# Three edits to a 41-stage audio tower kernel: the close of every block, the head groups and norm statistics of a random-feature attention, and the number formats of an integer softmax

## The chip, the core and the metric

The kernel runs on one core of a Trainium2 chip. A core has five engines with queues of their own: PE (TensorE, matrix multiplication), DVE (VectorE) and ACT (ScalarE) for elementwise work, POOL (GpSimd), and SP (SyncE), which here only issues DMAs. Engines wait for each other by semaphores that the kernel names. The metric is the time of one execution on the device in microseconds (us), the median of the runs; less is better.

## The reference

Four layers of an audio tower on 32 sequences, of which 87 tokens each are kept (2784 tokens of 192 features). Two pieces matter here. The first is the attention of layer 0 with random features ("performer"), 12 heads of 16 columns, 64 features per head:

```python
h = _layernorm(x, ln1_g, ln1_b)
qkv = h.reshape(B, N, H, Dh).transpose(0, 2, 1, 3)
u = jnp.einsum('bhnd,md->bhnm', xn, proj)
# stab: maximum of u per token (query) or head (key); features: exp(u - diag - stab) + EPS
...
x = x + attn
h2 = _layernorm(x, ln2_g, ln2_b)
```

The second is the softmax of layer 2, whose scores are quantized to integers between -128 and 127 steps:

```python
x_int = x / scale
x_int = x_int - jnp.max(x_int, axis=-1, keepdims=True)
n = 30.0
x0_int = jnp.floor(-0.6931 / scale)
x_int = jnp.maximum(x_int, n * x0_int)
q = jnp.floor(x_int / x0_int)
r = x_int - x0_int * q
...
z = r * (r + b_int) + c_int
exp_int = jnp.maximum(jnp.floor(z * jnp.exp2(n - q)), 0.0)
...
ratio = jnp.round(exp_sum / jnp.maximum(exp_int, 1.0))
```

## The kernel before

**Stages.** The program is a list of 41 numbered stages; a number stands ahead of each name in the profile (`9_l0f_mlp`, `29_log_int`). Each stage is one block: every engine has its own instruction list for it, written by hand in the order in which it runs, and no scheduler moves anything. At a block's end stands a barrier of all engines, so a stage ends when its last engine does. As part of that close POOL runs a drain. When more than 100 semaphores have been used since the last time, the next stage's opening first clears them (L104 and L105, a second barrier); before the change this falls after stages 9, 25, 35 and 41.

**Expert stages.** Four stages run a mixture of experts: 9 and 40 over 51 tiles of tokens, 25 and 36 over 29. POOL fetches each tile with an indirect DMA (L818) and stores its result with another (L822), so these four blocks have 102, 102, 58 and 58 indirect DMAs. POOL's own close comes last in them, since it waits for the last store.

**Performer (stage 2, `performer_stage`, L1055).** 32 batches of 87 tokens. Per batch, PE turns the normed tokens (`p_turn`, L1154, two blocks of 96 columns, that is six heads each), multiplies them with `perf_proj` to get `p_u`, the 64 features of the 12 heads (L1164), turns the maxima (L1172, L1176) and the features (L1184), and forms contexts and outputs (L1192 to L1206). `perf_proj` is block diagonal: 96 rows for six heads, 384 columns. The matmul of the first half is issued twice and eight times in batch 4 (`again`): work without a result, for the sake of TensorE's clock. DVE takes the maximum of `p_u` per head (L1317), subtracts it (L1326) and does ten more steps per batch; every eighth batch it also norms the next eight (`prepare`, L1303 to L1305) or sums their squares (L1311). `Y`, the normed tokens, lies with tokens on 87 partitions. Each finished batch goes out to DRAM (L1135); after every eight the tokens come back as tiles of 128 into `l0a_x` (L1139), the last tile by itself (L1142). The norm of stage 3 computes 22 `bn_stats` of these tiles (L166), and then mean, variance and the normed tiles (L200).

```python
again = 4 if b == 4 else 1
for k in HALVES * again * [0] + [1]:
    ins = t.matmul(p_u[:, k, 0:HH * M], yT[b % 2][:, k, :], proj[:].rearrange("p h m -> p (h m)"),
                   start=True, stop=True)
```

**Integer softmax (stage 29, `log_int_stage`, L2969).** 16 units of two batches. The scores of a unit lie in PSUM as 17 chunks of 87 keys on 128 partitions (1479 elements). DVE finds the 17 maxima in PSUM (L3110, L3112, `find_top`), ACT turns the scores to int32 `raw` (L3057) and the maxima to steps (L3059), DVE clips the maxima (L3116, L3118), forms `x`, the clipped score less the maximum (L3121), and bounds it (L3124). ACT computes the quotient `quo` (L3068), DVE the remainder `rem` (L3136), ACT the power of two and the polynomial (L3082, L3084, L3086), DVE their product `e` (L3147), its sums (L3159, L3161), ACT a first guess of the reciprocal (L3099, L3101), DVE a Newton step (L3128, L3130) and the ratio (L3141), whose rounding gives the weights (L3092, L3152, L3154). PE turns the weights and multiplies them with V; ACT copies the turned weights out (`wT`, L3075, L3076), DVE stores the result (L3165). DVE's order in a pass `j`: store, `take_off_top`, Newton of the unit before, remainder, division of the unit before, `find_top` of the next unit, `e`, weights of the unit before, sums.

## Time and profile before

| | us |
|---|---|
| runs | 2592.27, 2597.72, 2598.04 (median 2597.72) |
| the profiled execution, its own time | 2600.14 |
| its span in the profile | 2598.4 |
| busy in the span: PE, DVE, ACT, POOL | 1668.8, 1465.6, 1103.4, 333.9 |
| mean granted clock of TensorE, share of full | 0.782 |
| stage 2, performer: first work to last of its DMAs | 69.4 to 356.3 |
| stage 3, norm | 356.6 to 384.6 |
| stage 29, integer softmax | 1510.5 to 1814.3 |
| expert stages 9, 25, 36, 40, first work to last of DVE | 561.1 to 690.6, 1255.5 to 1399.6, 2069.4 to 2214.6, 2309.3 to 2554.0 |

A barrier stands between stages, so the span is the sum of the stages and the gaps between them, and each stage has its own bound.

### The profile page before, as it was taken

The page shows a single profiled execution, that of the slowest core. Times are in us where ns is not written, and L with a number is a line of the kernel's source. Part 1 is how long each engine was busy: PE and PEld are TensorE (multiplying, and loading weights), DVE is VectorE, ACT ScalarE, POOL GpSimd, SP SyncE. Part 2 cuts the span into 40 slices and gives each one's busy share as a digit, 9 for nine tenths or more (in the row PEclk, how much of TensorE's full clock was granted, in tenths as well). Part 3 has the DMA queues.
Part 4 walks back from the last instruction along what each step waited for, and adds up shares of the span by engine and source line. Part 5 has one row for each costly group of instructions (what it writes and reads, how often), then busy time and mean ns, then how long its engine had stood idle before and what let it go on. Part 6 is the DMA issues. An engine that isn't in the chain of part 4 may idle for free. (4 is left out here: it accounts for less than half of the span.)

```text
span 2598.4 us, 36214 instructions
## 1 busy us (share of the span) xinstructions
PE 1668.8 (64%) x11716; PEld 1376.1 (53%) x11716; DVE 1465.6 (56%) x2836; ACT 1103.4 (42%) x2234; POOL 333.9 (13%) x409
## 2 busy tenths in 40 slices
PE   3688859758513677565695923322497199459993
PEld 2366748647402334354695522322387199359992
DVE  6587942441277899768223569998714411443223
ACT  4466743312234687652121438886332155312220
POOL 0000000027400000000331000000000142024430
PEclk9677959979855788776798956655599599779996
DMA  3200010215400000003573000000002264437763
GB/s 82 61 16 16 21 25 1 78 54 161 152 12 2 7 5 5 1 2 110 167 215 121 6 6 5 5 4 1 8 4 87 82 185 143 131 118 223 221 209 133
DMA packets 135519, 187.18 MB, mean 72 GB/s; under 512 B 49408, under 2 KB 110275, under 8 KB 135219
## 3 DMA queue, kind: packets, MB, share of 16 engines
q1 hardware_dynamic: 117431, 148.14, 18.4%
q0 software_dynamic: 15360, 35.05, 4.8%
q10 hardware_dynamic: 2556, 1.77, 0.3%
q8 instruction: 98, 1.61, 0.2%
q14 instruction: 74, 0.61, 0.1%
HBM read 148.35 MB, written 32.96 MB: 70 GB/s over the span
## 5 line engine op out<-in xcount | busy, mean ns | idle before, releaser
L955 DVE TENSOR_TENSOR 40_l3f_mlp_hidden<-40_l3f_mlp_gate,40_l3f_mlp_first 128x512 f32<-128x512 f32 x51 | 35.0, 687 | 173.1 <-ACT 40_l3f_mlp_gate L933 106.0
L2436 PE MATMUL 14_pla_line<-14_pla_low,ident 128*128 128x435 f32 x96 | 67.5, 869 | 62.0 <-ACT 14_pla_low L2484 62.0
L2636 PE MATMUL 29_log_int_turned<-identb,29_log_int_ratio 128*87 128x128 bf16 x272 | 32.7, 315 | 107.3 <-DVE 29_log_int_ratio L3154 107.3
L848 PE MATMUL 40_l3f_mlp_first<-40_l3f_mlp_xT,40_l3f_mlp_w 128*128 128x128 f32 x816 | 101.1, 278 | 0.0
L1164 PE MATMUL 2_performer_p_u<-perf_proj,2_performer_yT 96*87 96x384 f32 x204 | 93.2, 606 | 8.2 <-DVE 2_performer_arg L1326 7.0
L848 PEld LDWEIGHTS 40_l3f_mlp_first<-40_l3f_mlp_xT,40_l3f_mlp_w 128*128 128x128 f32 x816 | 96.9, 195 | 0.0
L2636 PEld LDWEIGHTS 29_log_int_turned<-identb,29_log_int_ratio 128*87 128x87 bf16 x272 | 29.2, 193 | 108.9 <-DVE 29_log_int_ratio L3154 108.9
L969 DVE TENSOR_TENSOR 36_l3a_mlp_y<-36_l3a_mlp_second,l3a_experts_b_rows 128x192 f32<-128x192 f32 x29 | 10.4, 357 | 132.3 <-issue 102.2
L2647 PE MATMUL 29_log_int_p_out<-l2a_vb,29_log_int_wT 87*87 87x16 bf16 x384 | 30.9, 222 | 83.6 <-ACT 29_log_int_wT L3076 83.6
L971 DVE TENSOR_SCALAR 9_l0f_mlp_y<-9_l0f_mlp_second,l0f_routing_weight 128x192 f32<-128x192 f32 x51 | 21.3, 418 | 107.7 <-DMA l0f_results<-9_l0f_mlp_y,l0f_routing_put 83.1
L862 PE MATMUL 40_l3f_mlp_second<-l3f_experts_w,40_l3f_mlp_hidden 128*128 x408 | 79.9, 339 | 0.0
L933 ACT ACTIVATE 40_l3f_mlp_gate<-40_l3f_mlp_first 128x512 f32<-128x512 f32 x51 | 30.5, 597 | 114.8 <-PE 40_l3f_mlp_first L853 114.8
L955 DVE TENSOR_TENSOR 25_l1f_mlp_hidden<-25_l1f_mlp_gate,25_l1f_mlp_first 128x512 f32<-128x512 f32 x29 | 19.9, 687 | 99.1 <-ACT 25_l1f_mlp_gate L933 99.1
L2647 PEld LDWEIGHTS 29_log_int_p_out<-l2a_vb,29_log_int_wT 87*87 87x87 bf16 x384 | 29.4, 191 | 86.1 <-ACT 29_log_int_wT L3076 86.1
L2464 ACT ACTIVATE l1a_p<-14_pla_f,l1a_recip 128x87 int16<-128x87 f32 x272 | 71.7, 354 | 7.2 <-DVE l1a_recip L2555 7.2
L929 ACT ACTIVATE 36_l3a_mlp_hidden<-36_l3a_mlp_first,l3a_experts_b_cols 128x128 f32<-128x128 f32 x174 | 48.1, 375 | 60.3 <-PE 36_l3a_mlp_first L853 60.3
L896 ACT ACT_TABLE_LOAD x4 | 5.1, 1283 | 158.4 <-PEq L589 124.0
L2436 PEld LDWEIGHTS 14_pla_line<-14_pla_low,ident 128*128 128x128 f32 x96 | 26.3, 290 | 86.3 <-ACT 14_pla_low L2484 64.1
L862 PEld LDWEIGHTS 40_l3f_mlp_second<-l3f_experts_w,40_l3f_mlp_hidden 128*128 128x128 f32 x408 | 64.9, 189 | 6.4 <-issue 0.3
L822 POOL DMA_INDIRECT l3f_results<-40_l3f_mlp_y,l3f_routing_put x51 | 49.7, 974 | 131.7 <-DVE 40_l3f_mlp_y L971 131.7
L862 PE MATMUL 36_l3a_mlp_second<-l3a_experts_w,36_l3a_mlp_hidden 128*128 x348 | 64.3, 335 | 0.5 <-ACT 36_l3a_mlp_hidden L929 0.3
L886 PE MATMUL 9_l0f_mlp_first<-9_l0f_mlp_xT,9_l0f_mlp_w 96*128 96x128 f32 (+1 forms) x408 | 57.9, 287 | 2.9 <-ACT 9_l0f_mlp_xT L911 1.9
(898 smaller groups left out, 5183.3 us busy)
## 6 DMA issues: line engine op xcount, KB each, us to landing
40_l3f_mlp_w<-in_L_ffn_w_dram SPq DMA_DIRECT2D x51, 768.0 KB
25_l1f_mlp_w<-in_L_ffn_w_dram SPq DMA_DIRECT2D x29, 768.0 KB, 4.6
36_l3a_mlp_w<-in_L_attn_W_dram SPq DMA_DIRECT2D x29, 576.0 KB, 3.9
9_l0f_mlp_w<-in_L_ffn_down_w_dram SPq DMA_DIRECT2D x102, 96.0 KB
l3a_experts_w<-in_L_attn_W_dram SPq DMA_DIRECT2D x8, 576.0 KB, 8.8
14_pla_blocks<-l1a_qkb SPq DMA_DIRECT2D x192, 5.4 KB, 1.8
l1f_experts_w<-in_L_ffn_w_dram SPq DMA_DIRECT2D x8, 384.0 KB, 6.4
29_log_int_blocks<-l2a_qkb SPq DMA_DIRECT2D x192, 5.4 KB, 1.8
```

What stands on the lines that cost most here:

```text
L822: nc.gpsimd.indirect_dma_start(route.results, to(i), y[i % NY][:], None).then_inc(put[i % NY], 16)
L848: nc.tensor.matmul(to(t + a * PAIRS), of[:, t + a * PAIRS, :], at[:, 0, :], start=(t == 0), stop=True, skip_group_check=True)
L862: ins = nc.tensor.matmul(second[j % 2][:, 0:D], hidden[j % 2][:, t, :], ex.w2[:, ds(expert[j], 1), t, :].rearrange("p a w -> p (a w)"), st ...
L886: ins = nc.tensor.matmul(first[j % 2][a][:, t // 4, t % 4, :], w1[j % NW][0:n, k, cols:cols + 128], xT[j % 2][0:n, k, :], start=(k == 0), ...
L929: ins = nc.scalar.activation(out[:, t], src[:, t // PAIRS, t % PAIRS, :], func, bias=ex.b1_cols[:, ds(e, 1), t])
L933: nc.scalar.activation(out[:], src[:, 0, 0:HT, :], func).then_inc(done, 1)
L955: v.tensor_tensor(hidden[j % 2][:], gate[j % 2][:], first[j % 2][1][:, 0, 0:HT, :], ALU.mult).then_inc(hidden_done, 1)
L1164: ins = t.matmul(p_u[:, k, 0:HH * M], yT[b % 2][:, k, :], proj[:].rearrange("p h m -> p (h m)"), start=True, stop=True)
L2436: nc.tensor.matmul(to_w[:, n], kit.ident[:], of_w[:, n], start=start, stop=stop)
L2464: ins = a(P[:, j, n, :], f[j % 2][:, n * NT:(n + 1) * NT], ACT.Copy, scale=recip[:, j, n:n + 1])
L2636: ins = nc.tensor.transpose(turned[:, n // 8, (n % 8) * 128:(n % 8 + 1) * 128], w[:, n * NT:(n + 1) * NT], kit.identb[:])
L2647: ins = nc.tensor.matmul(p_out[:, s // 2, at:upto], wT[:, s, h * NT:(h + 1) * NT], VB[:, 2 * unit + s // 2, at:upto], start=True, stop=True)
```

## The change

**The close of blocks.** Every block (29 places in the code) is opened with `no_gpsimd_drain=True`: POOL's drain at the end of a block goes. In the built program the other engines then issue their drain and the semaphore update that reports it as two instructions where it was one. Because the performer uses five more semaphores, the clearing of semaphores falls elsewhere: after stages 8, 19, 29 and 38 (before: 9, 25, 35 and 41).

**Performer.** `yT` and `perf_proj` have 128 rows: a block of `Y` has eight heads, and the second block overlaps the first (columns 64 to 191). The first matmul gives heads 0 to 7 in 512 columns, the second heads 8 to 11 in 256. `p_u` lies contiguous. The `bn_stats` of stage 3 are taken in the performer: `take_stats` in passes 15, 23 and 31 and after the last one, for 5, 5, 6 and 5 tiles, and one for the last tile; each waits for the reload of its tiles, which now has a semaphore of its own (`part[q]`). Stage 3 gets the statistics given.

**Integer softmax.** `raw`, `quo` are int16 and `score`, `x`, `rem` bf16, laid out with keys outermost and 18 chunks innermost (1566 elements; the 18th is padding). ACT reads the scores first, DVE clips them into `score`, and the maximum comes from halving: 87 keys to 44 to 22, then one reduction. `x` is `score` less the maximum. `power` and `z` are read from the new layout with a stride and written in the old one, and from there all is as before. POOL also clears `raw` ahead of the first DMA. ACT's order changes: the scores of the next unit right behind the quotient, the rounding of the ratio ahead of the copies of `wT`.

```diff
-        block = ctx.enter_context(nc.Block())
+        block = ctx.enter_context(nc.Block(no_gpsimd_drain=True))
...
-            for h in range(HEADS // 2):
+            for h in range(EIGHT):
...
-            yT = several("yT", [KP, HALVES, NT], 2)
+            yT = several("yT", [TP, HALVES, NT], 2)
...
-            u_of = p_u[:, :, 0:HH * M].rearrange("t k (h m) -> t k h m", h=HH)
+            u_of = p_u[:].rearrange("t k w -> t (k w)")[:, 0:HEADS * M].rearrange("t (h m) -> t h m", h=HEADS)
...
+            part = [kit.sem(ctx, f"part{q}") for q in range(NB // PREP)]
+            upto = [0] + [min((q + 1) * PREP * NT // TP, TN - 1) for q in range(NB // PREP)]
...
-                        upto = min((b + 1) * NT // TP, TN - 1)
-                        sp.dma_start(X2[:, done:upto, :], rows[done * TP:upto * TP].rearrange("(i p) d -> p i d", p=TP))\
-                            .then_inc(loaded, 16)
-                        done = upto
+                        q = b // PREP
+                        a, z = upto[q:q + 2]
+                        sp.dma_start(X2[:, a:z, :], rows[a * TP:z * TP].rearrange("(i p) d -> p i d", p=TP))\
+                            .then_inc(part[q], 16)
+                sp.wait_ge(made, 12)
                 sp.dma_start(X2[0:LAST, TN - 1, :], rows[(TN - 1) * TP:TOKENS]).then_inc(loaded, 16)
-                sp.wait_ge(loaded, 16 * (2 + NB // PREP + 1))
+                sp.wait_ge(loaded, 16 * 3)
+                for sem in part:
+                    sp.wait_ge(sem, 16)
...
-                        ins = t.transpose(p_turn[:, k * NT:(k + 1) * NT], Y[:, b, k * KP:(k + 1) * KP],
+                        ins = t.transpose(p_turn[:, k * NT:(k + 1) * NT], Y[:, b, k * 64:k * 64 + TP],
...
                     again = 4 if b == 4 else 1
-                    for k in HALVES * again * [0] + [1]:
-                        ins = t.matmul(p_u[:, k, 0:HH * M], yT[b % 2][:, k, :], proj[:].rearrange("p h m -> p (h m)"),
-                                       start=True, stop=True)
+                    for k, h in HALVES * again * [(0, 0)] + [(1, EIGHT // 2)]:
+                        ins = t.matmul(p_u[:, k, 0:(EIGHT - h) * M], yT[b % 2][:, k, :],
+                                       proj[:, h:EIGHT, :].rearrange("p h m -> p (h m)"), start=True, stop=True)
                     ins.then_inc(u_done, 1)
...
-                    v.tensor_reduce(rmax[b % 2][:].rearrange("t (k h) -> t k h", k=2), u_of, AX.X,
-                                    ALU.max).then_inc(rmax_ready, 1)
+                    v.tensor_reduce(rmax[b % 2][:], u_of, AX.X, ALU.max).then_inc(rmax_ready, 1)
...
+                def take_stats(q):
+                    dve.wait_ge(part[q], 16)
+                    for i in range(*upto[q:q + 2]):
+                        v.bn_stats(stats[:, i, :], X2[:, i, :]).then_inc(stats_done, 1)
...
+                    q = (b - 7) // PREP - 1
+                    if b % PREP == 7 and q >= 0:
+                        take_stats(q)
+                take_stats(NB // PREP - 1)
+                dve.wait_ge(loaded, 16 * 3)
+                v.bn_stats(stats[:, TN - 1, :], X2[:, TN - 1, :]).then_inc(stats_done, 1)
+                dve.wait_ge(stats_done, TN)
...
-        norm_stage(kit, X2, TP, dst_t=XT, g=gb[:, 0, :], b=gb[:, 1, :], after=[arrived], doubled=doubled)
+        norm_stage(kit, X2, TP, dst_t=XT, g=gb[:, 0, :], b=gb[:, 1, :], stats=stats, after=[arrived], doubled=doubled)
...
-        x, rem, e, near, guess = (kit.sb(ctx, n, [128, UW]) for n in ("x", "rem", "e", "near", "guess"))
-        raw, quo, power = (kit.sb(ctx, n, [128, UW], I32) for n in ("raw", "quo", "power"))
+        z, e, near, guess = (kit.sb(ctx, n, [128, UW]) for n in ("z", "e", "near", "guess"))
+        power = kit.sb(ctx, "power", [128, UW], I32)
+        raw, quo = (kit.sb(ctx, n, [128, NT, EVEN_CHUNKS], I16) for n in ("raw", "quo"))
+        score, x, rem = (kit.sb(ctx, n, [128, NT, EVEN_CHUNKS], BF16) for n in ("score", "x", "rem"))
+        half, quarter = (kit.sb(ctx, n, [128, w, EVEN_CHUNKS], BF16) for n, w in (("half", 44), ("quarter", 22)))
...
+            nc.gpsimd.memset(raw[:], 0.0).then_inc(made, 1)
 
         @block.sync
         def _(sp):
-            sp.wait_ge(made, 5)
+            sp.wait_ge(made, 6)
...
+                wide, rest = in_banks(ps)
+                a(raw[:, :, 0:15].rearrange("r k (c n) -> r c n k", c=3), wide.rearrange("r c (n k) -> r c n k", k=NT),
+                  ACT.Copy, scale=s_qk)
+                a(raw[:, :, 15:CHUNKS].rearrange("r k n -> r n k"), by_chunk(rest), ACT.Copy,
+                  scale=s_qk).then_inc(raw_ready, 1)
...
-                    a(quo[:], x[:], ACT.Copy, scale=inv_x0).then_inc(quo_ready, 1)
+                    a(quo[:], x[:], ACT.Identity, bias=to_floor, scale=inv_x0).then_inc(quo_ready, 1)
+                if j + 1 < U:
+                    take(j + 1)
...
+                    a(by_chunk(power[:]), by_key(quo), ACT.Identity, bias=bias[:, 1:2], scale=-2.0 ** 23).then_inc(power_ready, 1)
+                    act.wait_ge(rem_ready, j + 1)
+                    a(by_chunk(z[:]), by_key(rem), ACT.Square, bias=half_b).then_inc(squared, 1)
...
             def find_top(j):
-                wide, rest = in_banks(ps)
-                dve.wait_ge(scores_done, j + 1)
-                v.tensor_reduce(top[:, 0:15].rearrange("r (c n) -> r c n", c=3),
-                                wide.rearrange("r c (n k) -> r c n k", k=NT), AX.X, ALU.max).then_inc(top_found, 1)
-                v.tensor_reduce(top[:, 15:CHUNKS], by_chunk(rest), AX.X, ALU.max).then_inc(top_found, 1)
+                dve.wait_ge(raw_ready, j + 1)
+                v.tensor_scalar(score[:], raw[:], -128.0, 127.0, ALU.max, ALU.min).then_inc(clipped, 1)
+                dve.wait_ge(clipped, j + 1)
+                v.tensor_tensor(half[:], score[:, 0:44, :], score[:, NT - 44:NT, :], ALU.max).then_inc(halved, 1)
+                dve.wait_ge(halved, j + 1)
+                v.tensor_tensor(quarter[:], half[:, 0:22, :], half[:, 22:44, :], ALU.max).then_inc(quartered, 1)
+                dve.wait_ge(quartered, j + 1)
+                v.tensor_reduce(top[:], quarter[:].rearrange("r k n -> r n k"), AX.X, ALU.max).then_inc(top_ready, 1)
 
             def take_off_top(j):
-                dve.wait_ge(top_rounded, j + 1)
-                v.tensor_scalar(top[:], top[:], MAGIC - 128.0, MAGIC + 127.0, ALU.max, ALU.min).then_inc(top_cut, 1)
-                dve.wait_ge(top_cut, j + 1)
-                v.tensor_scalar(top[:], top[:], -MAGIC, lift, ALU.add, ALU.subtract).then_inc(top_ready, 1)
                 dve.wait_ge(top_ready, j + 1)
-                dve.wait_ge(raw_ready, j + 1)
-                v.scalar_tensor_tensor(by_chunk(x[:]), by_chunk(raw[:]), -128.0, across(top[:], 2, NT), ALU.max,
-                                       ALU.subtract).then_inc(less_ready, 1)
+                v.tensor_tensor(x[:], score[:], across(top[:], 1, NT), ALU.subtract).then_inc(less_ready, 1)
                 dve.wait_ge(less_ready, j + 1)
-                v.tensor_scalar(x[:], x[:], lift, x_min, ALU.min, ALU.max).then_inc(xs_ready, 1)
+                v.tensor_scalar(x[:], x[:], x_min, None, ALU.max).then_inc(xs_ready, 1)
...
-                v.tensor_tensor(e[:], rem[:], power[:].bitcast(F32), ALU.mult).then_inc(e_ready, 1)
+                v.tensor_tensor(e[:], z[:], power[:].bitcast(F32), ALU.mult).then_inc(e_ready, 1)
```

One batch of the performer on PE, before. `p_turn` is the turned block of tokens, `p_u` the features, `p_top` the turned maxima, `p_qT` the turned features:

```order
L1154 MATMUL 2_performer_p_turn<-ident,perf_y 96x87 x2
L1206 MATMUL 2_performer_p_out<-perf_c,2_performer_qT 87x68 x6
L1172 MATMUL 2_performer_p_top<-ident,2_performer_rmax 12x87
L1164 MATMUL 2_performer_p_u<-perf_proj,2_performer_yT 87x384 x3
L1176 MATMUL 2_performer_p_top<-ident,2_performer_kmax 87x87
L1184 MATMUL 2_performer_p_qT<-ident,2_performer_arg 128x87 x6
```

The same batch of the performer on PE, after:

```order
L1160 MATMUL 2_performer_p_turn<-ident,perf_y 128x87 x2
L1212 MATMUL 2_performer_p_out<-perf_c,2_performer_qT 87x68 x6
L1178 MATMUL 2_performer_p_top<-ident,2_performer_rmax 12x87
L1170 MATMUL 2_performer_p_u<-perf_proj,2_performer_yT 87x512 x2
L1170 MATMUL 2_performer_p_u<-perf_proj,2_performer_yT 87x256
L1182 MATMUL 2_performer_p_top<-ident,2_performer_kmax 87x87
```

Nothing moved; two of the three `p_u` matmuls went from 384 to 512 columns, one to 256, and the turned blocks from 96 rows to 128.

One pass of the integer softmax on DVE, before, from the maxima of the next unit to `x` of that unit:

```order
L3110 TENSOR_REDUCE 29_log_int_top<-29_log_int_ps 128x15
L3112 TENSOR_REDUCE 29_log_int_top<-29_log_int_ps 128x2
L3147 TENSOR_TENSOR 29_log_int_e<-29_log_int_rem,29_log_int_power 128x1479
L3152 TENSOR_SCALAR 29_log_int_ratio<-29_log_int_ratio 128x1479
L3154 TENSOR_SCALAR 29_log_int_ratio<-29_log_int_ratio 128x1479
L3159 TENSOR_REDUCE 29_log_int_total<-29_log_int_e 128x17
L3161 TENSOR_SCALAR 29_log_int_total<-29_log_int_total 128x17
L3165 TENSOR_SCALAR l2a_cx<-29_log_int_p_out 87x384
L3116 TENSOR_SCALAR 29_log_int_top<-29_log_int_top 128x17
L3118 TENSOR_SCALAR 29_log_int_top<-29_log_int_top,l2a_con 128x17
L3121 SCALAR_TENSOR_TENSOR 29_log_int_x<-29_log_int_raw,29_log_int_top 128x1479
L3124 TENSOR_SCALAR 29_log_int_x<-29_log_int_x,l2a_con 128x1479
```

The same pass on DVE, after:

```order
L3129 TENSOR_SCALAR 29_log_int_score<-29_log_int_raw 128x1566
L3131 TENSOR_TENSOR 29_log_int_half<-29_log_int_score 128x792
L3133 TENSOR_TENSOR 29_log_int_quarter<-29_log_int_half 128x396
L3135 TENSOR_REDUCE 29_log_int_top<-29_log_int_quarter 128x18
L3164 TENSOR_TENSOR 29_log_int_e<-29_log_int_z,29_log_int_power 128x1479
L3169 TENSOR_SCALAR 29_log_int_ratio<-29_log_int_ratio 128x1479
L3171 TENSOR_SCALAR 29_log_int_ratio<-29_log_int_ratio 128x1479
L3176 TENSOR_REDUCE 29_log_int_total<-29_log_int_e 128x17
L3178 TENSOR_SCALAR 29_log_int_total<-29_log_int_total 128x17
L3182 TENSOR_SCALAR l2a_cx<-29_log_int_p_out 87x384
L3139 TENSOR_TENSOR 29_log_int_x<-29_log_int_score,29_log_int_top 128x1566
L3141 TENSOR_SCALAR 29_log_int_x<-29_log_int_x,l2a_con 128x1566
```

Two reductions over the scores and two small clips went; one clip of all scores, two halvings and a short reduction stand in their place, ahead of `e`.

One pass of the integer softmax on ACT, before:

```order
L3057 ACTIVATE 29_log_int_raw<-29_log_int_ps,l2a_con 128x1305
L3057 ACTIVATE 29_log_int_raw<-29_log_int_ps,l2a_con 128x174
L3059 ACTIVATE 29_log_int_top<-29_log_int_top,29_log_int_bias,l2a_con 128x17
L3099 ACTIVATE 29_log_int_guess<-29_log_int_e,29_log_int_bias 128x1479
L3101 ACTIVATE 29_log_int_guess<-29_log_int_guess 128x1479
L3068 ACTIVATE 29_log_int_quo<-29_log_int_x,l2a_con 128x1479
L3075 ACTIVATE 29_log_int_wT<-29_log_int_turned 87x2x512 x2
L3076 ACTIVATE 29_log_int_wT<-29_log_int_turned 87x4x32
L3082 ACTIVATE 29_log_int_power<-29_log_int_quo,29_log_int_bias 128x1479
L3084 ACTIVATE 29_log_int_rem<-29_log_int_rem,l2a_con 128x1479
L3086 ACTIVATE 29_log_int_rem<-29_log_int_rem,l2a_con 128x1479
L3092 ACTIVATE 29_log_int_ratio<-29_log_int_guess,29_log_int_bias 128x1479
```

The same pass on ACT, after:

```order
L3121 ACTIVATE 29_log_int_guess<-29_log_int_guess 128x1479
L3088 ACTIVATE 29_log_int_quo<-29_log_int_x,l2a_con 128x1566
L3076 ACTIVATE 29_log_int_raw<-29_log_int_ps,l2a_con 128x15x87
L3078 ACTIVATE 29_log_int_raw<-29_log_int_ps,l2a_con 128x2x87
L3095 ACTIVATE 29_log_int_power<-29_log_int_quo,29_log_int_bias 128x1479
L3097 ACTIVATE 29_log_int_z<-29_log_int_rem,l2a_con 128x1479
L3099 ACTIVATE 29_log_int_z<-29_log_int_z,l2a_con 128x1479
L3105 ACTIVATE 29_log_int_ratio<-29_log_int_guess,29_log_int_bias 128x1479
L3112 ACTIVATE 29_log_int_wT<-29_log_int_turned 87x2x512 x2
L3113 ACTIVATE 29_log_int_wT<-29_log_int_turned 87x4x32
L3119 ACTIVATE 29_log_int_guess<-29_log_int_e,29_log_int_bias 128x1479
```

The reading of the next unit's scores moved from behind the rounding of the ratio to right behind the quotient, the small rounding of the maxima went, and `wT` now comes after `ratio`.

## Rows read from the trace of the kernel before

**Rows 1.** Windows: us; busy PE, PEld, DVE, ACT, POOL; clock; DMA share, GB/s.
```profile
170.00:190.00 20.00, 19.27 (x82) 15.26 (x81) 11.83 (x24) 11.08 (x19) 0.00 (x0) 0.50 0.11 32
263.29:323.43 60.14, 54.09 (x410) 42.10 (x410) 57.68 (x121) 46.47 (x86) 0.00 (x0) 1.00 0.07 21
872.00:874.00 2.00, 2.00 (x5) 1.08 (x4) 2.00 (x3) 1.84 (x2) 0.00 (x0) 0.50 0.08 14
874.00:876.00 2.00, 2.00 (x7) 1.22 (x6) 2.00 (x2) 1.13 (x1) 0.00 (x0) 0.91 0.02 4
1638.96:1656.10 17.14, 5.33 (x61) 4.96 (x61) 16.93 (x18) 14.07 (x14) 0.00 (x0) 0.60 0.03 4
```

**Rows 2.** Timeline of stages 2 and 14: start, us, engine, line, what [idle before].
```profile
165.13 0.31 PE L1172 MATMUL 2_performer_p_top<-ident,2_performer_rmax 87*12 87x87 f32 x1 [2.54 <-DVE 2_performer_rmax L1317]
...
177.36 4.05 PE L1164 MATMUL 2_performer_p_u<-perf_proj,2_performer_yT 96*87 96x384 f32 x6
...
188.25 4.05 PE L1164 MATMUL 2_performer_p_u<-perf_proj,2_performer_yT 96*87 96x384 f32 x6
...
193.49 1.74 DVE L1311 TENSOR_REDUCE 2_performer_diag<-perf_sq 87x96 f32<-87x1536 f32 x1
...
290.10 2.10 PE L1164 MATMUL 2_performer_p_u<-perf_proj,2_performer_yT 96*87 96x384 f32 x6
...
869.99 3.82 PE L2436 MATMUL 14_pla_line<-14_pla_low,ident 128*128 128x435 f32 x6 [3.73 <-ACT 14_pla_low L2484]
```

**Rows 3.** Windows from one maximum L1317 to a later one, same columns.
```profile
99.48:129.65 30.17, 26.73 (x128) 18.50 (x128) 18.53 (x36) 16.08 (x28) 0.00 (x0) 0.72 0.02 5
164.13:203.74 39.61, 36.55 (x146) 27.07 (x147) 25.47 (x51) 19.79 (x32) 0.00 (x0) 0.53 0.06 18
232.28:263.29 31.01, 27.81 (x116) 20.40 (x117) 19.55 (x40) 16.35 (x28) 0.00 (x0) 0.56 0.08 23
```

**Rows 4.** Timeline of stage 3, VectorE.
```profile
356.58 5.82 DVE L166 BATCH_NORM_STATS2 3_norm_st<-l0a_x 128x6 f32<-128x192 f32 x22 [6.85 <-PEq L1073]
```

**Rows 5.** Groups by line in stage 29: busy us, mean ns, idle before.
```profile
L3136 DVE SCALAR_TENSOR_TENSOR 29_log_int_rem<-29_log_int_quo,l2a_con,29_log_int_x 128x1479 f32<-128x1479 int32 x16 | 28.0, 1753 | 1.6 <-ACT 29_log_int_quo L3068 1.6
...
L3121 DVE SCALAR_TENSOR_TENSOR 29_log_int_x<-29_log_int_raw,29_log_int_top 128x1479 f32<-128x1479 int32 x16 | 27.2, 1699 | 0.6
...
L3084 ACT ACTIVATE 29_log_int_rem<-29_log_int_rem,l2a_con 128x1479 f32<-128x1479 f32 x16 | 24.4, 1528 | 3.3 <-DVE 29_log_int_rem L3136 2.2
...
L3110 DVE TENSOR_REDUCE 29_log_int_top<-29_log_int_ps 128x15 f32<-128x1305 f32 x16 | 24.1, 1509 | 12.3 <-PE 29_log_int_ps L2333 12.3
...
L3057 ACT ACTIVATE 29_log_int_raw<-29_log_int_ps,l2a_con 128x1305 int32<-128x1305 f32 x16 | 21.3, 1331 | 15.2 <-DVE 29_log_int_top L3112 15.2
...
L3124 DVE TENSOR_SCALAR 29_log_int_x<-29_log_int_x,l2a_con 128x1479 f32<-128x1479 f32 x16 | 16.8, 1049 | 0.6
...
L3152 DVE TENSOR_SCALAR 29_log_int_ratio<-29_log_int_ratio 128x1479 f32<-128x1479 f32 x16 | 14.8, 923 | 1.6 <-ACT 29_log_int_ratio L3092 1.6
...
L3112 DVE TENSOR_REDUCE 29_log_int_top<-29_log_int_ps 128x2 f32<-128x174 f32 x16 | 5.3, 330 | 0.0
...
L3118 DVE TENSOR_SCALAR 29_log_int_top<-29_log_int_top,l2a_con 128x17 f32<-128x17 f32 x16 | 3.8, 235 | 0.6
...
L3116 DVE TENSOR_SCALAR 29_log_int_top<-29_log_int_top 128x17 f32<-128x17 f32 x16 | 2.6, 164 | 2.1 <-ACT 29_log_int_top L3059 2.1
```

**Rows 6.** Two-byte VectorE work in stage 18: ns min/median/max, start, shapes.
```profile
L2595 DVE TENSOR_SCALAR 18_l1a_context_whole<-l1a_p,l1a_s_p x16: 594/596/607, 1098.2 to 1131.4; 128x1479 int16<-128x1479 int16 x16
...
L2598 DVE CAST 18_l1a_context_w<-18_l1a_context_whole x16: 548/549/551, 1098.8 to 1132.0; 128x1479 bf16<-128x1479 int16 x16
```

**Rows 7.** Timeline behind the four expert stages.
```profile
704.39 4.56 DVE L1870 TENSOR_TENSOR H<-H,l0f_gb 128x4224 f32<-128x4224 f32 x1 [13.79 <-PEq L105]
...
2222.41 0.25 POOL L992 MEMSET 37_l3a_out_back<- 32x192 f32 x1 [6.56 <-POOLq L772]
...
2565.58 0.56 POOL L992 MEMSET 41_l3f_out_back<- 32x192 f32 x2 [10.34 <-POOLq L772]
```

136 lines of the change are left out of this document (62 added, 74 removed).

## The prediction, made before the changed kernel was run

> **What bounds the kernel now.** The stages run one after the other, so I read them one by one, first with the windows (busy time of each engine and granted clock), then with the timeline at their edges, last with the groups by line.
>
> The performer has two regimes. At full clock VectorE is the bound: over the ten batches of the last window it is busy 57.7 of 60.14 us, a batch takes 6.01 us, and TensorE is at 1.00 [rows 1]. At half clock TensorE is the bound: busy 19.27 of 20 us at a granted clock of 0.50, with VectorE busy 11.83 [rows 1], and a batch takes 10.89 us, from one run of `p_u` matmuls at 177.36 to the next at 188.25 [rows 2]. The clock falls where VectorE is held up by `prepare` and TensorE waits 2.54 us for the maximum [rows 2], and stays down for batches. Three windows hold these stretches [rows 3]. The first is three batches, the second four, the third three; each holds one sum of squares (1.74 us of DVE [rows 2], about 1.95 with its scaling), and the first also six extra `p_u` matmuls, 4.2 us by a run of three in 2.10 us [rows 2]. Taken off: 30.17 - 18.0 - 1.95 - 4.2 = 6.0; 39.61 - 24.0 - 1.95 = 13.6; 31.01 - 18.0 - 1.95 = 11.0. Half clock costs 30.6 us.
>
> In the integer softmax a unit takes 17.14 us, VectorE is busy 16.93 of it, ScalarE 14.07 [rows 1]. VectorE is the bound.
>
> Behind the expert stages everything waits for POOL. From the end of POOL's last indirect DMA to its first work in the next stage it is idle 6.56 us where the stage had 58 such DMAs and 10.34 us where it had 102 [rows 7]: 3.78 / 44 = 0.086 us for each DMA, over a fixed 1.57 us. Stage 9 fits: VectorE is idle 13.79 us there, with a clearing of semaphores in it [rows 7]. I take this part, proportional to the DMAs, as the drain: 8.8 us behind stages 9 and 40, 5.0 behind 25 and 36, 27.6 in all. Nothing hides it.
>
> **The blocks' close.** The drains go. Two things can become of the 27.6 us. Either the work is gone (-27.6), or it is bookkeeping that POOL owes for each DMA and does in its next drain wherever that is. The only POOL drains left inside the program are those of the semaphore clearings, now after stages 19, 29 and 38. They stand behind the DMAs of stages 9, 25 and 36, with POOL alone working and all others waiting, so 8.8 + 5.0 + 5.0 = 18.8 us would be paid there and only the 8.8 of stage 40 saved. Proportionality to the DMAs, with the stores already landed, looks like work owed; I take -8.8 and keep -27.6 as the other end. Some 42 barriers get one more semaphore instruction on an engine; no row shows one alone, a few hundredths each: +2, between 0 and +3. Moving the clearings costs nothing by itself, since all engines wait at each.
>
> **The performer's matmuls.** Columns per batch go from 3 x 384 = 1152 to 2 x 512 + 256 = 1280. The run of 2.10 us at full clock [rows 2] becomes 2.33, under a VectorE that is the bound: nothing. If that cover is gone, at half clock, 4.05 becomes 4.50: +0.45 a batch. Batch 4's extra matmuls are not covered: six times 128 columns more, +1.5 us (4.2 us grows by a third). More columns alone make the loop longer.
>
> What can make it shorter is the clock. In stage 14 a run of matmuls with 128 rows starts at 869.99 after 3.73 us of idleness [rows 2]; the clock is 0.50 in 872 to 874 and 0.91 in 874 to 876 [rows 1], so it is granted back inside that stretch of uninterrupted work. In the performer a run of 4.05 us at 177.36, with almost no idleness before it, leaves the clock at 0.50, and so does the next at 188.25 [rows 2]. It does not return while TensorE is 96% busy [rows 1]. The difference that I see is rows: `p_u` and `p_turn` use 96, stage 14's matmuls 128, and the change raises them to 128. I forecast that each fall then ends in the first `p_u` run behind it, half a batch's excess (4.88 / 2 = 2.5 us) instead of three or four batches. Left are 7.5 of 30.6: -23.1, against +1.5 and about +0.3 for the longer runs at half clock. The ends: no effect of rows at all, and every fall ended at once (-30.6).
>
> The Trainium skill, "TensorE: Matmul & The Clock Gate", section "What's actually happening", says that a monitor sets the clock by how busy the array has been recently. By that rule rows count for nothing and this term is only its cost, which is rival B below; the window of 96% busy at 0.50 speaks against it.
>
> **The statistics.** 22 of them take 5.82 us alone at the head of stage 3 [rows 4], 0.265 each. 21 go into the performer. Those of passes 15 and 23 lie in a loop bound by VectorE: 2 x 5 x 0.265 = +2.7, unless they fall into half clock, where they are free. Pass 31's six are behind the last maximum, where TensorE's tail is the bound: free. Of the last group five can run once their tiles are back, and the last tile's after the end of SP's list, so 0.3 to 1.5 us stay: -5.8 + 1.4 = -4.4. The waits in passes 15 and 23 are for tiles stored a full eight batches earlier: no cost. SP's order is unchanged. Performer and norm together: -23.1 + 1.8 + 2.7 - 4.4 = -23.0.
>
> **The integer softmax.** Out of VectorE's unit go 1.51 + 0.33 + 0.16 + 0.24 + 1.70 + 1.05, and the old remainder 1.75 [rows 5]: 6.74 us. In come the clip (int16 to bf16, 1566 elements) and the bound of `x`, both with one two-byte input: rows at 1479 elements take 0.596 and 0.549 [rows 6], so 0.60 each. A four-byte operation with two inputs costs about 0.16 us (17 elements) plus 1.05 ns an element, from 164 ns and 1699 ns [rows 5]. The new reduction of 396 elements: 0.58. The new remainder, mixed int16 and bf16: 1.80, the row's rate. Two halvings (792 and 396 elements) and the subtraction (1566) have two two-byte inputs, which no row shows. At the four-byte rate: 0.99 + 0.58 + 1.80; at double: 0.57 + 0.37 + 0.98. Nearest is the pair 923 ns (four bytes, one input [rows 5]) against 549 to 596 (two bytes [rows 6]): two-byte operands go faster where one input is read. I take double. In: 0.60 + 0.57 + 0.37 + 0.58 + 0.98 + 0.60 + 1.80 = 5.50, net -1.24, less 0.1 for one more pair of dependent steps: -1.1 a unit, -17 over 15 units.
>
> The Trainium skill, "VectorE: DVE Perf Modes", section "The perf-mode tier table", gives two-input bf16 operations twice the rate and reductions the single one. No run here shows the first yet.
>
> ScalarE stays under the bound, near 13.8 us of 16.0: it loses the small rounding (0.4) and gains 6% on the quotient. From the quotient to the last polynomial step it needs some 8 us; VectorE's own work up to `e` is 9.0, so `e` does not wait. Given back at the ends: POOL's clear of `raw` ahead of the first DMA (0 to 2), unit 0's `power` behind the scores of unit 1, which are not there yet (about 2), and `wT` behind `ratio`, a step of 1.5, in the last passes. Together +6: -11. Ends: at the single rate +1.4 a unit, so +10; with the remainder at double rate too, -23.
>
> **The sum.** 2600.1 - 23.0 - 11 - 8.8 + 2 = 2559.3 against the profiled execution's own time, which is 2.4 above the median of the runs: 2557.
>
> **Rivals.**
> A. The drains' work is gone, not deferred: 18.8 less, 2538. For it: nothing in the trace shows POOL busy with it elsewhere. Against: the time grows with the count of DMAs.
> B. Rows don't move the clock: +23.1 and +1.5 or so for wider runs in all half-clock batches, 2581. For it: at the end of that stretch the clock did come back with 96 rows, as its mean of 0.53 says [rows 3]. Against: the comparison above.
> C. Two-byte inputs at the four-byte rate: the softmax ends at +10 instead of -11, 2578.
> D. Stage 40's drain is owed too, and is paid at the program's end: 2566.
> E. Slower: ScalarE's strided two-byte accesses. It writes `raw` (1331 ns) and reads for the power and the square (1.53 us each, as 1528 ns [rows 5]) at a step of 36 bytes. If such access costs k times as much, ScalarE's unit is 13.8 + 4.4 (k - 1); it becomes the bound at k = 1.5, the whole kernel is slower than before from k = 2.3 or so, and k = 3 gives a unit of 22.6, +99: 2656. For it: no row of this trace shows such a step on ScalarE. Against: its times follow the count of elements, int32 or f32, PSUM or SBUF.
>
> **Chances.** Forecast 0.43, A 0.25, B 0.13, C 0.10, D 0.06, E 0.03. The range of 8 in 10 takes in A and B with their spread: 2530 to 2584. About 0.3%, 8 us, is what a measurement of this kernel can tell from no change. The mixtures of B, C and D with each other reach "same": 0.04; slower, from E and what I did not see: 0.04; faster 0.92.
>
> **What would show it.** Performer: clock 1.00 from one `p_u` run after each fall, batches at 6.01 us, and stage 2's end near 338 instead of 356.3; if rows don't count, windows of 10 or 20 us at 0.50 remain. Stage 3 starts with the mean. Softmax: a unit of 16.0 us with the subtraction near 1 us; 1.8 would be C, and ScalarE gapless with VectorE waiting would be E. Close: next stage's first work 1.6 us after POOL's last DMA; a gap of over 10 us at the clearing after stage 19, and of 6 to 7 after 29 and 38, would be the deferral, without them it is A. The forecast is wrong if stages that the diff doesn't touch move by more than the barriers, or if the clock elsewhere shifts with the phase of the stages ahead.

## The result: 2% slower, and the profile after

The changed kernel takes 2646.1 us (median of 9 runs, 2639.0 to 2666.0) against 2594.5 before (10 runs). The ratio is 1.0202, 95% interval 1.0177 to 1.0228: slower, by some 52 us. That it is slower is clear of the noise; whether by more than 2% is not, since the interval has 1.02 inside. The forecast was 2557, with 2530 to 2584 as its range. The profiled execution took 2641.1 us, its span is 2639.4, 41.0 more than that of before.

Added up over the stages of the two traces (the two rows of "all other" depend on where unnumbered work is put, by some 0.4 us in their differences, and by several us in the gaps themselves):

| | before | after | difference |
|---|---|---|---|
| stage 2, to the last output (the last six statistics, 1.7 us, fall into the gap behind it) | 280.3 | 264.8 | -15.5 |
| stage 3 | 28.0 | 21.0 | -7.0 |
| stage 29 | 303.8 | 395.1 | +91.3 |
| the four gaps behind stages 9, 25, 36, 40 (with 4.7 us of stage 10's first VectorE steps in both columns) | 42.2 | 12.3 | -29.9 |
| all other gaps between stages | 78.1 | 87.1 | +9.0 |
| all other stages together | 1853.3 | 1848.5 | -4.8 |

These sum to +43.1; the other 2 us are the clearing of semaphores after stage 41, which now stands elsewhere. Of the +9.0 in the other gaps some 6 are the moved clearings: +2.0, +1.5, +2.0 and +2.6 behind stages 8, 19, 29 and 38, where they stand now, and -2.1 behind stage 35. Another 1.8 is the gap ahead of stage 3. The close gains over three times what its part of the sum held, the performer with stage 3 a little less than forecast, and the softmax loses 91 us where 11 were to be gained.

**The softmax.** One unit of stage 29 in the windows of the kernel after (columns as in [rows 1]), which answers to the last row of [rows 1]:

```profile
1637.73:1660.31 22.58, 5.17 (x61) 4.89 (x61) 16.36 (x16) 21.24 (x13) 0.00 (x0) 0.50 0.02 3
```

22.58 us instead of 17.14. VectorE is busy 16.36 of them and no longer the bound; ScalarE went from 14.07 to 21.24. The groups by line say where (busy us, mean ns, idle before):

```profile
L3076 ACT ACTIVATE 29_log_int_raw<-29_log_int_ps,l2a_con 128x1305 int16<-128x1305 f32 x16 | 93.9, 5866 | 14.6 <-PE 29_log_int_ps L2348 14.6
...
L3097 ACT ACTIVATE 29_log_int_z<-29_log_int_rem,l2a_con 128x1479 f32<-128x1479 bf16 x16 | 46.7, 2917 | 0.4 <-DVE 29_log_int_rem L3153 0.4
L3095 ACT ACTIVATE 29_log_int_power<-29_log_int_quo,29_log_int_bias 128x1479 int32<-128x1479 int16 x16 | 46.5, 2908 | 0.0
...
L3153 DVE SCALAR_TENSOR_TENSOR 29_log_int_rem<-29_log_int_quo,l2a_con,29_log_int_x 128x1566 bf16<-128x1566 int16 x16 | 29.5, 1843 | 1.8 <-ACT 29_log_int_quo L3088 1.8
...
L3164 DVE TENSOR_TENSOR 29_log_int_e<-29_log_int_z,29_log_int_power 128x1479 f32<-128x1479 f32 x16 | 27.2, 1700 | 67.6 <-ACT 29_log_int_z L3099 67.6
...
L3088 ACT ACTIVATE 29_log_int_quo<-29_log_int_x,l2a_con 128x1566 int16<-128x1566 bf16 x16 | 27.1, 1692 | 23.5 <-DVE 29_log_int_x L3141 23.5
L3099 ACT ACTIVATE 29_log_int_z<-29_log_int_z,l2a_con 128x1479 f32<-128x1479 f32 x16 | 24.4, 1527 | 0.5
...
L3078 ACT ACTIVATE 29_log_int_raw<-29_log_int_ps,l2a_con 128x174 int16<-128x174 f32 x16 | 19.7, 1229 | 0.0
...
L3139 DVE TENSOR_TENSOR 29_log_int_x<-29_log_int_score,29_log_int_top 128x1566 bf16<-128x1566 bf16 x16 | 15.4, 962 | 0.0
...
L3131 DVE TENSOR_TENSOR 29_log_int_half<-29_log_int_score 128x792 bf16<-128x792 bf16 x16 | 9.2, 572 | 0.6
L3129 DVE TENSOR_SCALAR 29_log_int_score<-29_log_int_raw 128x1566 bf16<-128x1566 int16 x16 | 9.1, 571 | 46.9 <-ACT 29_log_int_raw L3078 46.9
```

The reading of 1305 scores, now written as int16 at a step of 36 bytes, takes 5866 ns instead of 1331 [rows 5], that of the 174 others 1229. The power (L3095) and the square (L3097), which read two-byte data at that step, take 2908 and 2917 ns; the polynomial's second step (L3099), all in a row, takes the 1527 it took [rows 5]. VectorE's new operations are as forecast: 962 ns for the subtraction, 572 for the halving, 571 for the clip.

The timeline of ScalarE over a unit and VectorE's waits show how the engines meet (the number in brackets is the idle time before, and what ended it):

```profile
1652.59 1.69 ACT L3088 ACTIVATE 29_log_int_quo<-29_log_int_x,l2a_con 128x1566 int16<-128x1566 bf16 x1 [1.27 <-DVE 29_log_int_x L3141]
1654.19 5.88 ACT L3076 ACTIVATE 29_log_int_raw<-29_log_int_ps,l2a_con 128x1305 int16<-128x1305 f32 x1
1659.57 1.24 ACT L3078 ACTIVATE 29_log_int_raw<-29_log_int_ps,l2a_con 128x174 int16<-128x174 f32 x1
1660.31 2.90 ACT L3095 ACTIVATE 29_log_int_power<-29_log_int_quo,29_log_int_bias 128x1479 int32<-128x1479 int16 x1
```

```profile
1645.06 1.70 DVE L3164 TENSOR_TENSOR 29_log_int_e<-29_log_int_z,29_log_int_power 128x1479 f32<-128x1479 f32 x1 [4.33 <-ACT 29_log_int_z L3099]
...
1660.84 0.57 DVE L3129 TENSOR_SCALAR 29_log_int_score<-29_log_int_raw 128x1566 bf16<-128x1566 int16 x1 [1.58 <-ACT 29_log_int_raw L3078]
```

The scores of the next unit are read right behind the quotient and ahead of the power, so their 6.1 us (1654.19 to 1660.31) stand in the chain quotient, power, square, polynomial, `e`. VectorE waits 4.33 us for that chain and 1.58 us for the scores. The whole unit is a ring through both engines: 15.05 us on ScalarE from the quotient to the end of the polynomial (1652.59 to the equivalent of 1645.06 one unit later), 7.53 us from the start of `e` on VectorE to the start of the quotient, nearly all VectorE's work up to the bounded `x`.

**The close.** The rows that answer to [rows 7]:

```profile
675.96 4.56 DVE L1885 TENSOR_TENSOR H<-H,l0f_gb 128x4224 f32<-128x4224 f32 x1 [3.63 <-PEq L774]
```

```profile
1374.31 0.25 POOL L994 MEMSET 26_l1f_out_back<- 32x192 f32 x1 [1.78 <-POOLq L774]
```

```profile
2271.33 0.25 POOL L994 MEMSET 37_l3a_out_back<- 32x192 f32 x1 [1.75 <-POOLq L774]
```

```profile
2608.55 0.56 POOL L994 MEMSET 41_l3f_out_back<- 32x192 f32 x2 [2.25 <-PEq L985]
```

POOL is idle 1.75 us where it was 6.56, and 2.25 where it was 10.34; VectorE 3.63 where it was 13.79 (the clearing moved from there too). And nothing is paid later: behind stage 29, where a clearing now follows 58 indirect DMAs, the gap is 2.30 us.

```profile
1868.39 3.42 DVE L2262 TENSOR_SCALAR l2a_cx<-l2a_cx,l2a_con 87x6144 f32<-87x6144 f32 x1 [2.30 <-PEq L106]
```

**The performer.** Windows that answer to [rows 3], from one maximum to the same later one, and one of full clock:

```profile
97.81:124.45 26.64, 23.11 (x128) 14.64 (x129) 18.52 (x36) 16.23 (x28) 0.00 (x0) 0.90 0.02 6
161.19:189.33 28.14, 23.58 (x146) 16.22 (x147) 25.13 (x52) 18.96 (x32) 0.00 (x0) 0.88 0.09 25
221.14:244.05 22.91, 19.35 (x116) 13.72 (x117) 19.38 (x39) 16.03 (x28) 0.00 (x0) 0.85 0.11 31
283.58:308.41 24.83, 22.81 (x170) 17.38 (x170) 23.34 (x50) 19.80 (x37) 0.00 (x0) 1.00 0.12 36
```

The three stretches take 26.64, 28.14 and 22.91 us instead of 30.17, 39.61 and 31.01, together 23.1 less, at mean clocks of 0.90, 0.88 and 0.85 instead of 0.72, 0.53 and 0.56. At full clock four batches take 24.83 us, 6.21 each, where they took 6.01.

### The profile page after: what moved, and what is told of

It reads as the page before. It is cut to its first block and busy times, and to the rows that moved or that the text cites. A ratio compares the mean times of both kernels' runs of the same rounds, so it can differ in the third digit from the quotient of the medians.

```text
span 2639.4 us, 36339 instructions
## 1 busy us (share of the span) xinstructions
PE 1648.1 (62%) x11734; PEld 1356.1 (51%) x11734; DVE 1456.2 (55%) x2834; ACT 1219.4 (46%) x2218; POOL 335.3 (13%) x410
## 5 line engine op out<-in xcount | busy, mean ns | idle before, releaser
L3076 ACT ACTIVATE 29_log_int_raw<-29_log_int_ps,l2a_con 128x1305 int16<-128x1305 f32 x16 | 93.9, 5866 | 14.6 <-PE 29_log_int_ps L2348 14.6
L1170 PE MATMUL 2_performer_p_u<-perf_proj,2_performer_yT 128*87 128x512 f32 (+1 forms) x204 | 93.6, 603 | 10.6 <-DVE 2_performer_arg L1331 9.4
L973 DVE TENSOR_SCALAR 9_l0f_mlp_y<-9_l0f_mlp_second,l0f_routing_weight 128x192 f32<-128x192 f32 x51 | 21.3, 417 | 108.2 <-DMA l0f_results<-9_l0f_mlp_y,l0f_routing_put 83.2
L3164 DVE TENSOR_TENSOR 29_log_int_e<-29_log_int_z,29_log_int_power 128x1479 f32<-128x1479 f32 x16 | 27.2, 1700 | 67.6 <-ACT 29_log_int_z L3099 67.6
L1170 PEld LDWEIGHTS 2_performer_p_u<-perf_proj,2_performer_yT 128*87 128x87 f32 x204 | 33.1, 176 | 59.6 <-issue 57.0
```

The lines of the kernel that those rows point to most:

```text
L1170: ins = t.matmul(p_u[:, k, 0:(EIGHT - h) * M], yT[b % 2][:, k, :], proj[:, h:EIGHT, :].rearrange("p h m -> p (h m)"), start=True, stop=True)
L3076: a(raw[:, :, 0:15].rearrange("r k (c n) -> r c n k", c=3), wide.rearrange("r c (n k) -> r c n k", k=NT), ACT.Copy, scale=s_qk)
L3164: v.tensor_tensor(e[:], z[:], power[:].bitcast(F32), ALU.mult).then_inc(e_ready, 1)
```

## The experiments

The theory after the trace: three independent parts, the close and the performer gaining, and a softmax whose loss is the price of ScalarE's accesses at a step. Its rivals: the parts act on each other (owed drains, the clock's state), or ScalarE pays for two-byte data as such; and for the clock, columns rather than rows.

**One part at a time.** Four kernels: the one before with only the blocks' close, only the performer's part (with stage 3), only the softmax, and the changed kernel with the softmax of before. Their edits are the corresponding parts of the diff above; the first is only

```diff
-        block = ctx.enter_context(nc.Block())
+        block = ctx.enter_context(nc.Block(no_gpsimd_drain=True))
```

> The kernel before with only the blocks' close changed. Theory 1 (the drain's work is gone, as the trace of the changed kernel suggests: no gap at the semaphore clearings): 27 us less than before, about 2568, and the gap behind stage 36 shrinks from 6.6 us to about 1.6. Theory 2 (work is owed and paid at the next clearing, where now the clearings stand right behind stages 9, 25 and 35 as in the kernel before): most of it paid there again, and only about 14 us saved, 2581.

Measured: 2576.7 us (10 runs) against 2597.1 (19 runs), ratio 0.994 [0.990, 0.998]. The median lies between the two theories (2568 and 2581) and doesn't decide; the trace does, for theory 1: here the clearings stand where they stood, right behind stages 9, 25 and 35, and still nothing of the drains comes back.

```profile
2205.36 0.25 POOL L992 MEMSET 37_l3a_out_back<- 32x192 f32 x1 [1.74 <-POOLq L772]
```

POOL is idle 1.74 us behind stage 36, not 6.56. The four gaps sum to 15.7 us instead of 42.2 (-26.5), all other gaps grow by 1.6 us. Of the 25 us that this should save, the medians show 20.5 with an interval of some 11 us on either side; in the trace stage 2 is 2.3 us longer, with the stretches at half clock in other places.

> The kernel before with only the performer's 128 rows, the contiguous features and the statistics taken in the loop. Theory 1 (parts add up): the 21 us that stages 2 and 3 lost in the trace, about 2573. Theory 2 (part of those 21 us comes from the other edits or the state of the clock in that one execution): within 10 us of before.

Measured: 2576.5 (10 runs) against 2597.1, ratio 0.990 [0.987, 0.993], 20.6 less. Stage 2 takes 260.7 us, stage 3 21.1. Theory 1.

> The kernel before with only the new integer softmax. Theory 1 (ScalarE's strided accesses alone make the loss): stage 29 takes 395 us instead of 304, the kernel 2594 + 91 = 2685. Theory 2 (some of it is owed to the missing drains or the moved clearing): clearly under 2670.

Measured: 2686.2 (4 runs) against 2597.1, ratio 1.032 [1.026, 1.039]; stage 29 takes 395.1 us, to a tenth what it takes in the changed kernel. Theory 1: drains and clearings have no part in it.

> The changed kernel with the integer softmax of before: close and performer alone. If parts add up, 27 + 21 us less than before: about 2547. If the deferred work of the drains shows up once the clearings fall elsewhere, 2555 or more.

Measured: 2552.1 (4 runs), ratio 0.981 [0.975, 0.987], 45 less than before. This too lies between the two expectations (2547, and 2555 or more), and again the gap decides: behind stage 29, with a clearing and without the new softmax, VectorE is idle 2.29 us.

```profile
1782.01 3.42 DVE L2262 TENSOR_SCALAR l2a_cx<-l2a_cx,l2a_con 87x6144 f32<-87x6144 f32 x1 [2.29 <-PEq L106]
```

The parts add up within the spread: -20.5, -20.6 and +89.1 make +48; the changed kernel has +49 against this 2597.1, and +52 against the 2594.5 of its own comparison.

**What makes ScalarE slow.** The next three leave all else of the changed kernel alone. They, the middle way and the two on the clock were executed once each, so their stages are compared and not their totals. First the order in which ScalarE goes through the scores, with the same layout of `raw`:

```diff
-                a(raw[:, :, 0:15].rearrange("r k (c n) -> r c n k", c=3), wide.rearrange("r c (n k) -> r c n k", k=NT),
+                a(raw[:, :, 0:15].rearrange("r k (c n) -> r k c n", c=3), wide.rearrange("r c (n k) -> r k c n", k=NT),
...
-                a(raw[:, :, 15:CHUNKS].rearrange("r k n -> r n k"), by_chunk(rest), ACT.Copy,
+                a(raw[:, :, 15:CHUNKS], rest.rearrange("r (n k) -> r k n", k=NT), ACT.Copy,
```

> The changed kernel, but ScalarE goes through the scores in the order in which raw lies: it reads PSUM with a step of 348 bytes and writes 15 int16 in a row. Theory 1 (what costs is the write of two-byte elements at a step of 36 bytes): the reading of 1305 scores, 5.87 us in the changed kernel, comes down to between 1.3 and 3 us, a unit from 22.6 to about 19, stage 29 from 395 to about 340 us. Theory 2 (any step on either side costs the same): it stays near 5.9 us and the stage at 395.

Measured: stage 29 takes 323.5 us, the kernel 2573.5 against 2598.2 for the kernel before. Groups by line:

```profile
L3095 ACT ACTIVATE 29_log_int_power<-29_log_int_quo,29_log_int_bias 128x1479 int32<-128x1479 int16 x16 | 46.2, 2889 | 0.0
...
L3076 ACT ACTIVATE 29_log_int_raw<-29_log_int_ps,l2a_con 128x1305 int16<-128x1305 f32 x16 | 21.3, 1332 | 14.6 <-PE 29_log_int_ps L2348 14.6
...
L3078 ACT ACTIVATE 29_log_int_raw<-29_log_int_ps,l2a_con 128x174 int16<-128x174 f32 x16 | 11.5, 720 | 0.0
```

1332 ns: the step of 348 bytes on the PSUM side costs nothing at all, the step on the SBUF side had cost 4.5 us. Theory 1, at its lower end, though the stage gains more than the 55 us expected. 72 of the 91 us come from the two readings of the scores. The small piece, which writes two elements in a row and then steps, takes 720 ns instead of 1229. In the kernel before it took 393:

```profile
L3057 ACT ACTIVATE 29_log_int_raw<-29_log_int_ps,l2a_con 128x174 int32<-128x174 f32 x16 | 6.3, 393 | 0.0
```

Power and square stay at 2.9 us.

Then the size of the element, with the step kept in elements (in bytes it doubles, from 36 to 72):

```diff
-        raw, quo = (kit.sb(ctx, n, [128, NT, EVEN_CHUNKS], I16) for n in ("raw", "quo"))
+        raw, quo = (kit.sb(ctx, n, [128, NT, EVEN_CHUNKS], dt) for n, dt in (("raw", I32), ("quo", I16)))
```

> The changed kernel with raw as int32 in the same layout: the write has a step of 72 bytes, but whole four-byte words. Theory 1a (a two-byte element written alone costs extra, for instance since a word is read and written back): near 2.9 us, as the two reads with a step. Theory 1b (the step itself costs, whatever the size): 5.9 us or more. VectorE's clip then reads four bytes, about 1.0 instead of 0.57 us.

```profile
L3076 ACT ACTIVATE 29_log_int_raw<-29_log_int_ps,l2a_con 128x1305 int32<-128x1305 f32 x16 | 42.7, 2671 | 14.6 <-PE 29_log_int_ps L2348 14.6
```

2671 ns, theory 1a: a four-byte element written at a step of 72 bytes costs twice what it costs in a row, a two-byte element at 36 bytes 4.4 times. Stage 29 takes 342.3 us. Element size and byte step change together here, so which of the two makes the difference between 2.0 and 4.4, and by what mechanism, is not shown.

Then the layout. Two-byte data stay, chunks are outermost again (17 x 88, the last key of each is padding), and the halving runs inside a chunk:

```diff
-        raw, quo = (kit.sb(ctx, n, [128, NT, EVEN_CHUNKS], I16) for n in ("raw", "quo"))
-        score, x, rem = (kit.sb(ctx, n, [128, NT, EVEN_CHUNKS], BF16) for n in ("score", "x", "rem"))
+        raw, quo = (kit.sb(ctx, n, [128, CHUNKS, NT + 1], I16) for n in ("raw", "quo"))
+        score, x, rem = (kit.sb(ctx, n, [128, CHUNKS, NT + 1], BF16) for n in ("score", "x", "rem"))
...
-                v.tensor_tensor(half[:], score[:, 0:44, :], score[:, NT - 44:NT, :], ALU.max).then_inc(halved, 1)
+                v.tensor_tensor(half[:], score[:, :, 0:44], score[:, :, 44:88], ALU.max).then_inc(halved, 1)
...
-                v.tensor_tensor(x[:], score[:], across(top[:], 1, NT), ALU.subtract).then_inc(less_ready, 1)
+                v.tensor_tensor(x[:], score[:], across(top[:], 2, NT + 1), ALU.subtract).then_inc(less_ready, 1)
```

> The changed kernel with two-byte raw, quo, score, x and rem in the old order: 17 chunks of 88 keys (the 88th is -128), halving within a chunk, all accesses in a row. Theory 1 (the layout alone makes the loss, the number formats are sound): raw 1.33 us, power and square 1.53 each on ScalarE, unit near 16 us, stage 29 near 290 us, 14 below before. Rival (two-byte operands with a broadcast maximum whose inner step is 0 lose the double rate): the subtraction takes 1.8 us instead of 0.96, unit near 17, stage about 302. If ScalarE is slow with two-byte data in itself, raw and power stay above 2.5 us.

```profile
1639.02:1655.61 16.59, 5.17 (x64) 4.89 (x63) 16.35 (x18) 13.88 (x13) 0.00 (x0) 0.60 0.03 4
```

```profile
L3138 DVE TENSOR_TENSOR 29_log_int_x<-29_log_int_score,29_log_int_top 128x1496 bf16<-128x1496 bf16 x16 | 27.3, 1704 | 0.0
...
L3096 ACT ACTIVATE 29_log_int_z<-29_log_int_rem,l2a_con 128x1479 f32<-128x1479 bf16 x16 | 24.4, 1527 | 8.1 <-DVE 29_log_int_rem L3152 8.1
...
L3094 ACT ACTIVATE 29_log_int_power<-29_log_int_quo,29_log_int_bias 128x1479 int32<-128x1479 int16 x16 | 24.3, 1520 | 0.0
...
L3076 ACT ACTIVATE 29_log_int_raw<-29_log_int_ps,l2a_con 128x1305 int16<-128x1305 f32 x16 | 21.3, 1332 | 14.6 <-PE 29_log_int_ps L2348 14.6
...
L3130 DVE TENSOR_TENSOR 29_log_int_half<-29_log_int_score 128x748 bf16<-128x748 bf16 x16 | 8.8, 549 | 0.5
L3134 DVE TENSOR_REDUCE 29_log_int_top<-29_log_int_quarter 128x17 bf16<-128x374 bf16 x16 | 8.7, 547 | 0.6
```

Both happened. ScalarE is back at 1332, 1520 and 1527 ns with two-byte data in a row, so two-byte data in itself is harmless, and VectorE is the bound again (16.35 of 16.59 us). But the subtraction, whose maximum is now repeated along the innermost axis, takes 1704 ns instead of 962 for fewer elements, while the halving keeps its rate (549 for 748). Stage 29 takes 299.2 us, 4.6 below before, nearer to the rival's 302 than to the 290 without it. This run also has ScalarE's new order, the next scores ahead of the power, and over stage 29 VectorE waits for the polynomial 3.7 us in all, in two waits: with accesses in a row the order costs next to nothing.

A middle way keeps `x` with keys outermost (fast subtraction) and turns the order once, in the quotient and the remainder:

```diff
-                    a(quo[:], x[:], ACT.Identity, bias=to_floor, scale=inv_x0).then_inc(quo_ready, 1)
+                    a(by_chunk(quo[:]), by_key(x), ACT.Identity, bias=to_floor, scale=inv_x0).then_inc(quo_ready, 1)
...
-                v.scalar_tensor_tensor(rem[:], quo[:], neg_x0, x[:], ALU.mult, ALU.add).then_inc(rem_ready, 1)
+                v.scalar_tensor_tensor(by_chunk(rem[:]), by_chunk(quo[:]), neg_x0, by_key(x), ALU.mult, ALU.add).then_inc(rem_ready, 1)
```

> The changed kernel with keys outermost for raw, score and x, and chunks outermost for quo, rem and what follows. ScalarE writes raw in a row, reads x once with a step (quo, near 2.9 us), and power and square in a row (1.53 each); VectorE takes the step in the remainder. Theory 1 (only ScalarE pays for steps, VectorE's remainder stays near 1.75 us): ScalarE 15.4 us and VectorE 15.9 us a unit, stage 29 near 288 us, 16 below before. Rival (VectorE pays for the step too, as a factor of about two on the remainder): unit near 17.5 us, stage 310.

```profile
L3090 ACT ACTIVATE 29_log_int_quo<-29_log_int_x,l2a_con 128x1479 int16<-128x1479 bf16 x16 | 49.1, 3067 | 31.1 <-DVE 29_log_int_x L3143 31.1
L3155 DVE SCALAR_TENSOR_TENSOR 29_log_int_rem<-29_log_int_quo,l2a_con,29_log_int_x 128x1479 bf16<-128x1479 int16 x16 | 46.0, 2874 | 3.1 <-ACT 29_log_int_quo L3090 3.1
```

The rival: VectorE pays for the two-byte step as well, 2874 ns for the remainder (1479 elements) instead of 1843 (1566), a factor of 1.6, and stage 29 takes 311.7 us.

**What brings the clock back.** Both on the kernel without the new softmax. The first keeps 128 rows and goes back to 1152 columns, the second keeps 1280 columns and goes back to 96 rows:

```diff
-                    for k, h in HALVES * again * [(0, 0)] + [(1, EIGHT // 2)]:
-                        ins = t.matmul(p_u[:, k, 0:(EIGHT - h) * M], yT[b % 2][:, k, :],
-                                       proj[:, h:EIGHT, :].rearrange("p h m -> p (h m)"), start=True, stop=True)
+                    for k, h in HALVES * again * [(0, 0)] + [(1, 2)]:
+                        ins = t.matmul(p_u[:, k, 0:HH * M], yT[b % 2][:, k, :],
+                                       proj[:, h:h + HH, :].rearrange("p h m -> p (h m)"), start=True, stop=True)
```

> The variant without the new softmax, with 128 rows but the 1152 columns of before (heads 0 to 5 and 6 to 11). Theory 1 (rows bring the clock back, and the longer run is on the cycle that sets a batch at full clock): a batch takes 6.01 us instead of 6.21, and short stretches at 0.50 after each fall as in the changed kernel; stage 2 some 4 us shorter than with 1280 columns. Theory 2 (the columns bring the clock back): long stretches of 20 us and more at 0.50 and batches of 10.9 us, as before.

Measured: stage 2 takes 262.8 us, against 268.9 in the variant it starts from and 260.7 to 268.9 in all seven executions with 128 rows and 1280 columns; for the stage as a whole one execution shows no gain from fewer columns beyond that spread. A batch at full clock takes 6.01 us again, and the falls near batches 10 and 18 end within a batch or so:

```profile
161.20:168.00 6.80, 5.34 (x15) 2.92 (x16) 5.06 (x12) 3.09 (x4) 0.00 (x0) 0.50 0.00 0
168.00:185.00 17.00, 14.30 (x114) 11.56 (x113) 15.85 (x31) 13.01 (x25) 0.00 (x0) 1.00 0.14 42
```

```diff
-                        ins = t.transpose(p_turn[:, k * NT:(k + 1) * NT], Y[:, b, k * 64:k * 64 + TP],
+                        ins = t.transpose(p_turn[0:KP, k * NT:(k + 1) * NT], Y[:, b, k * KP:(k + 1) * KP],
...
-                    for k, h in HALVES * again * [(0, 0)] + [(1, EIGHT // 2)]:
-                        ins = t.matmul(p_u[:, k, 0:(EIGHT - h) * M], yT[b % 2][:, k, :],
-                                       proj[:, h:EIGHT, :].rearrange("p h m -> p (h m)"), start=True, stop=True)
+                    for k, h in HALVES * again * [(0, HH)] + (2 * again - 1) * [(0, 2)] + [(1, HH)]:
+                        ins = t.matmul(p_u[:, k, 0:h * M], yT[b % 2][0:KP, k, :],
+                                       proj[0:KP, 0:h, :].rearrange("p h m -> p (h m)"), start=True, stop=True)
```

> The variant without the new softmax, with the 96 rows of before and as many columns as the changed kernel (1280 a batch, by a repeated matmul of 128 columns). Theory 1 (rows bring the clock back): stretches at 0.50 of 20 us and more after the falls near batches 10 and 18, stage 2 some 15 us longer than the 269 of the variant with 128 rows. Theory 2 (columns, that is the length of the run, bring it back): the clock returns within a batch or two after every fall, stage 2 as with 128 rows.

```profile
168.30:185.40 17.10, 14.86 (x52) 10.40 (x53) 10.73 (x20) 8.88 (x13) 0.00 (x0) 0.50 0.11 34
231.00:274.00 43.00, 37.58 (x184) 28.20 (x185) 30.85 (x59) 23.93 (x40) 0.00 (x0) 0.68 0.06 19
```

Measured: stage 2 takes 282.9 us, as long as with 96 rows and 1152 columns (280.2 to 282.6 in three executions). After the fall near batch 10 the clock stays at 0.50 for at least 17.1 us, with TensorE busy 14.86 of them, and over the 43 us around batches 18 to 23 the mean is 0.68. At the same columns, rows are worth 14 to 22 us (282.9 less 268.9 to 260.7). Theory 1.

The granted clock in the traces says the same more directly. Between batch 5 and the last maximum the time at half clock (0.50) adds up to

| rows, columns | executions | us at 0.50 | longest stretch |
|---|---|---|---|
| 96, 1152 | 3 | 61.5 to 64.8 | 37.5 |
| 96, 1280 | 1 | 44.5 | 17.1 |
| 128, 1152 | 2 (the second is the last run below) | 23.8 | 6.8 |
| 128, 1280 | 7 | 6.8 to 30.6 | 6.8 |

So rows shorten the stretches. The columns may help too with 96 rows (44.5 against 61.5 and more), but that is one execution, and the longer matmuls take back what it gains. Up to batch 4 the clock is at 0.50 for most of the time in all of them. With 128 rows and 1152 columns it stays there throughout, with 1280 it is back for a few us, but so it is once in the kernel before, so this shows nothing sure of the columns.

**What the experiments point to.** The change's close; 128 rows with 1152 columns; the softmax with two-byte data and chunks outermost, where raw is halved directly and only the 17 maxima are clipped:

```diff
-                v.tensor_scalar(score[:], raw[:], -128.0, 127.0, ALU.max, ALU.min).then_inc(clipped, 1)
-                dve.wait_ge(clipped, j + 1)
-                v.tensor_tensor(half[:], score[:, :, 0:44], score[:, :, 44:88], ALU.max).then_inc(halved, 1)
+                v.tensor_tensor(half[:], raw[:, :, 0:44], raw[:, :, 44:88], ALU.max).then_inc(halved, 1)
...
-                v.tensor_tensor(x[:], score[:], across(top[:], 2, NT + 1), ALU.subtract).then_inc(less_ready, 1)
+                v.scalar_tensor_tensor(x[:], raw[:], -128.0, across(top[:], 2, NT + 1), ALU.max,
+                                       ALU.subtract).then_inc(less_ready, 1)
```

> What the experiments point to, together: blocks closed as in the change, the performer with 128 rows and 1152 columns and the statistics in the loop, and the softmax with two-byte data and chunks outermost, the halving done on raw itself (17 maxima clipped instead of 1496 scores, 0.16 instead of 0.54 us on VectorE, raw less maximum in one operation of 1.77 us). Expected: stage 29 near 293 us (304 before), stage 2 near 263 (280 before), the kernel near 2540, against 2552 for the change without its softmax. Rival: int16 halvings don't get the double rate that bf16 gets (0.55 and 0.35 us), then stage 29 stays near 302 and the kernel near 2549.

```profile
L3139 DVE SCALAR_TENSOR_TENSOR 29_log_int_x<-29_log_int_raw,29_log_int_top 128x1496 bf16<-128x1496 int16 x16 | 27.3, 1704 | 0.0
...
L3129 DVE TENSOR_TENSOR 29_log_int_half<-29_log_int_raw 128x748 int16<-128x748 int16 x16 | 8.7, 541 | 15.3 <-ACT 29_log_int_raw L3079 15.3
L3131 DVE TENSOR_TENSOR 29_log_int_quarter<-29_log_int_half 128x374 int16<-128x374 int16 x16 | 5.7, 354 | 0.5
```

Measured: 2539.9 us (6 runs) against 2600.2 before, ratio 0.9765 [0.9737, 0.9792], the lowest of all. Stage 2 takes 263.1 us, stage 29 295.9. int16 halvings have the rate of bf16 (541 and 354 ns).

## Why the prediction was wrong

**The step that failed** is one sentence in the part on the softmax: "ScalarE stays under the bound, near 13.8 us of 16.0". It priced the new accesses by the count of elements, although no row of the trace had such a step on ScalarE's SBUF side. Measured, ScalarE is busy 21.24 us of the unit. The four accesses take +4.54 and +0.84 us for the two pieces of raw and +1.38 and +1.39 for power and square, 8.2 in all; successive instructions overlap a little, so the busy time grows by less. The prediction had the mechanism as rival E, with the points from which it decides (k = 1.5 for the bound, and 2.3 for the whole kernel, where its own terms give 2.1) and the unit it would give at k = 3 (22.6 us; measured 22.58). That last agreement is luck in part: the factors are 4.4, 1.9 and 1.9, and the unit is not ScalarE's work alone, as E had it, but 21.24 us of it and 1.3 of waiting in the ring with VectorE. The prediction gave E 0.03 and left it out of the range. Its argument against E, that ScalarE's times follow the count of elements for int32 or f32 in PSUM or SBUF, was drawn from accesses in a row only, and said nothing of a step. An operand whose form no row shows is an unknown, and both its ends belong into the sum's range. The Trainium skill has a warning here that the prediction did not weigh: "SBUF — State Buffer", section "Door 1: The DMA port swizzle (why `[64,N]` ≈ `[32,N]`)", says that accesses stay at full rate only while at least two hit the same line of 16 bytes, and so lets two-byte data step by 8 elements. The layout steps by 18. The direction agrees with 5.87, 2.91 and 2.67 us; the factors of 4.4 and 1.9 are the runs', since the section gives none.

The cover was also lost as the scores' reading moved ahead of the power. The old order with the new layout was not run. But a unit can't be shorter than ScalarE's busy time, so of the 5.4 us that it grew the order makes at most 1.3 (22.58 - 21.24), and in the layout in a row, with the same order, it costs next to nothing.

**The errors partly cancel.** The softmax came out some 102 us above its term (+91 for -11), the close 18 below (-24.9 for -6.8, by the kernel with the close alone), the performer with stage 3 2 above. The forecast missed by 89, and with the best guess on the drains, rival A, it would have missed by 108.

Term by term:

- **The drains** were put at 27.6 us exposed, right (-26.5 with the clearings in place; the -29.9 in the four gaps of the changed kernel holds some 3.5 for the two clearings that left them). That 18.8 of them would be owed and paid at the next clearing was wrong; rival A held. Growing with the count of DMAs was no evidence of a debt, and the 0.25 given to A was too little.
- **Barriers and clearings**: +2 was right for the barriers (+1.6 in the kernel with the close alone), and moving the clearings costs nothing, as forecast: 8.1 us more behind stages 8, 19, 29 and 38, and 7.7 less behind 9, 25, 35 and 41.
- **The clock in the performer**: -23.1, or -21.3 with the longer runs, was forecast, 23.1 measured over the same three stretches with the longer runs in them. That rows do it was right, and rival B is out. With it goes, for this kernel, the rule that the prediction quoted from the Trainium skill, "TensorE: Matmul & The Clock Gate", section "What's actually happening", if busy is read as the share of time: behind the fall near batch 10 TensorE was busy 14.86 of 17.10 us with 96 rows and the clock stayed at 0.50, and with 128 rows it was busy 5.34 of 6.80 before the clock came back.
- **The longer run** was put at nothing under VectorE's cover. It costs 0.2 us a batch: the cover was not there. With 1152 columns a batch is back at 6.01, so the columns make it. Where it enters is read from one batch: the run stands in the ring maximum, subtraction, `p_u`, `p_top`, VectorE's next steps. In the timeline of the kernel after, `p_u` runs into the turned maximum (L1182), for which VectorE (L1360) waits:

```profile
286.35 2.31 PE L1170 MATMUL 2_performer_p_u<-perf_proj,2_performer_yT 128*87 128x512 f32 x6
288.50 0.24 PE L1182 MATMUL 2_performer_p_top<-ident,2_performer_kmax 87*87 87x87 f32 x1
```

```profile
288.30 0.37 DVE L1354 TENSOR_TENSOR 2_performer_kv<-perf_yv,2_performer_arg 87x204 f32<-87x204 f32 x1
288.78 0.16 DVE L1360 TENSOR_TENSOR 2_performer_arg<-2_performer_rmax,2_performer_p_top 87x12 f32<-87x12 f32 x1
```

  The second of these VectorE steps begins 0.11 us after the first has ended (288.30 + 0.37). In the kernel before it began 0.08 us ahead of that end (292.32 against 292.03 + 0.37):

```profile
292.03 0.37 DVE L1350 TENSOR_TENSOR 2_performer_kv<-perf_yv,2_performer_arg 87x204 f32<-87x204 f32 x1
292.32 0.15 DVE L1356 TENSOR_TENSOR 2_performer_arg<-2_performer_rmax,2_performer_p_top 87x12 f32<-87x12 f32 x1
```

- **Unforeseen falls of the clock**: short ones near batches 6, 17 and 22, 1.2 us each over a batch of 6.21, and the longer batches. The performer and stage 3 together gained 20.7 and not 23.0: stage 4 starts at 364.3 instead of 385.7, 21.4 earlier, but the performer had also started 0.7 earlier.
- **The statistics** were put at -4.4 at the end: stage 3 lost 7.0, and the gap ahead of it grew by 1.8, so -5.2. In passes 15 and 23 they cost 1.3 us each, as forecast (batches of 7.51 and 7.52 instead of 6.21).
- **VectorE's new operations** were right within 0.02 us for the two-input ones (572, 366, 962 against 570, 370, 980). The double rate that the Trainium skill ("VectorE: DVE Perf Modes", section "The perf-mode tier table") gives for them holds here, but not where the maximum is repeated along the innermost axis (1704). The short reduction was under-priced at 580 ns; it steps by 36 bytes and took 856.

```profile
L3135 DVE TENSOR_REDUCE 29_log_int_top<-29_log_int_quarter 128x18 bf16<-128x396 bf16 x16 | 13.7, 856 | 0.5
L3133 DVE TENSOR_TENSOR 29_log_int_quarter<-29_log_int_half 128x396 bf16<-128x396 bf16 x16 | 5.9, 366 | 0.5
```

- **VectorE's unit** was to lose 1.24 us and lost 0.57 (16.93 to 16.36 busy). The reduction makes 0.28 of the difference. Most of the rest is that the forecast subtracted whole durations, while VectorE's instructions overlap at their edges: the durations of a unit add up to 17.77 us before and 16.85 after. So the softmax was worth less than 11 us even with ScalarE under the bound.

## What to carry to other kernels

Before a layout is turned for one engine, list who else reads and writes it and at what step: here a gain of 0.6 us a unit on VectorE was bought with 7 us on ScalarE. If a turn is needed, let it fall on the PSUM side of ScalarE's copy: a read there at a step of 348 bytes cost nothing here. And an operand form that the trace doesn't show should be measured or widen the range, above all when it is issued in every unit by the engine that is next in line to be the bound.

## What the runs showed of the hardware

- ScalarE, 1305 elements from PSUM to SBUF: 1.33 us when SBUF is written in a row, with int32 or int16, and with PSUM read in a row or at a step of 348 bytes; 2.67 us for int32 at a step of 72 bytes; 5.87 us for int16 at 36 bytes. Two-byte SBUF data read at a step of 36 bytes: 2.91 us for 1479 elements instead of 1.52.
- VectorE, the remainder from int16 and bf16: 1.84 us for 1566 elements in a row, 2.87 for 1479 when `x` is read at a step of 36 bytes.
- VectorE: a two-input bf16 operation takes 962 ns for 1566 elements when the repeated operand is a row of 18 in storage order, and 1704 ns for 1496 when each value is repeated along the innermost axis. A short reduction of 396 bf16 elements takes 856 ns when it steps by 36 bytes, and 547 for 374 in a row.
- POOL's drain at a block's end took 26.5 us behind 320 indirect DMAs, 0.083 each, and taking it out deferred nothing to the clearings behind them.
- The clock came back sooner under matmuls of 128 rows than of 96: stretches at 0.50 in the loop of at most 6.8 us in nine executions against up to 37.5 in four. Behind the fall near batch 10, it was 6.8 us at 0.50 with TensorE busy 5.34 of them (128 rows, 1152 columns) against 17.1 us, busy 14.86 (96 rows, 1280 columns).
